# Two fp32r parts in two row groups instead of three bf16 parts, with the twelve steps of an attention unit reordered

## The chip, the cores and the metric

One core of one Trainium2 chip runs the whole kernel. The metric is the device time of one execution in microseconds; the kernel before has a median of 1388.84 us over 3 runs. Engines are named as in the profile: PE (TensorE, matmuls), PEld (its weight loads), DVE (VectorE), ACT (ScalarE), POOL (GpSimd) and SP (SyncE, which here only issues DMAs). T, R and V below are this document's names for three kinds of matmul of the attention stage.

## What is computed

Two layers over x of shape (4, 1024, 256). The first one is layer norm, causal attention with 16 heads of size 16, and a mixture of 8 experts beside it; the second a recurrence and a gated feed-forward net. The change touches the attention of the first layer alone:

```python
q = jnp.einsum('bld,dhe->blhe', x, Wq)
k = jnp.einsum('bld,dhe->blhe', x, Wk)
v = jnp.einsum('bld,dhe->blhe', x, Wv)
a = jnp.einsum('bqhd,bkhd->bhqk', q, k) / Dh ** 0.5
a = jnp.where(mask, a, NEG_INF)          # causal
a = jax.nn.softmax(a, axis=-1)
o = jnp.einsum('bhqk,bkhd->bqhd', a, v)
```

The router of the experts takes hard choices, and all values are float32, so q·k is computed from several narrower parts of q and k whose products are summed.

## The kernel before

Four stages follow one another, each a block with a barrier: `build_project` (layer norm, router, q, k and v), `build_attend` (attention), `build_experts` and `build_finish`.

**Project.** The rows are taken in 8 chunks of 512. For each chunk n and each of 4 groups m of 128 columns of q and k, PE computes `qk` in PSUM from six fp32r matmuls (`query_key`), ACT rounds it into the first bf16 part (L444), DVE takes the rest (L589), ACT rounds that into the second part (`mid`, L436) and POOL subtracts for the third (L319). SP stores the three parts to `qk_parts` in HBM (L277). POOL also makes the low parts of the next chunk's rows (`low_rows`, L310). Woven into the same loop, DVE searches one bit of the router's limit per m: L594, L596, L598, L572, L574, L578, with a small counting matmul (L375) in between. The tail of the stage ranks the tokens on DVE.

**Attend.** A unit is one batch row and four heads (a "quad" q); there are 16. `qst` and `kst` hold for each quad the parts of queries and keys stacked along the rows, as `TERMS` lists the products: six terms of 16 rows each make 96 rows, the four heads lie side by side in the free dimension. `load_term` fetches them from HBM, 12 DMAs and one for the values per unit, issued three units ahead at step 2 (`LOAD_NEXT`). Then:

- R: `row_tile`, 48 per unit. One matmul of 96 rows makes scores with queries in the partitions (L872, bank `score`, 3 buffers); DVE takes the row maximum, with the causal mask added (L979) or without (L983). They run one to two units ahead.
- `split_max` on DVE splits the negated maximum in three bf16 parts, six small steps; PE turns them (`turn_max`, L878) at step 9 (`TURN_MAX`), ACT copies them (L936), and SP writes them by three DMAs (L771) as rows 96 to 98 of `qst`, against rows of ones in `kst`. So the next matmul gives score minus maximum.
- T: 48 per unit, 4 in each of 12 steps. One matmul of 99 rows makes scores with keys in the partitions (L910, bank `scoreT`, 3 buffers), and ACT takes the exponential (L954). POOL clears the masked triangle (L838).
- V: `values`, four fp32 matmuls per step in four column groups of 17, two steps behind (L891). ACT copies the sums out twice per unit (L948).

PE issues in the order of `slot`: in each step four times T then R, with V after the third R. A T waits until the exponential three before it is done, an R until the maximum three before it is done, and step 0 until the rows with the maximum have landed. The 12 steps of a unit are (query half, key tile) in natural order, and the R tiles go head by head in the order of `HALVES`, so that wide and narrow ones mix in a step. A T has 512, 384, 256 or 128 columns, as has an R.

Of the kernel before, what the change touches and what calls it, by code (L numbers as in the profile page):

```python
# [17 lines left out]
F32 = mybir.dt.float32  # L18
F32R = mybir.dt.float32r
BF16 = mybir.dt.bfloat16  # L20
# [6 lines left out]
P = 128  # L27
# [10 lines left out]
PARTS = 3  # L38
# [9 lines left out]
TERMS = [(0, 0), (0, 1), (1, 0), (1, 1), (0, 2), (2, 0)]  # L48
# [31 lines left out]
def build_constants(nc, ctx, g):  # L80
# [5 lines left out]
    g.identb = sb("identb", [P, P], BF16)  # L86
    filled = ctx.enter_context(nc.semaphore("filled"))
    cut = ctx.enter_context(nc.semaphore("cut"))
    with nc.Block() as block:
        @block.gpsimd  # L90
        def _(pool):
            nc.gpsimd.memset(g.ident[:, :], 0.0).then_inc(filled, 1)
            nc.gpsimd.memset(g.identb[:, :], 0.0).then_inc(filled, 1)
            pool.wait_ge(filled, 2)
            for t in (g.ident, g.identb):
                nc.gpsimd.affine_select(out=t[:, :], in_=t[:, :], compare_op=ALU.not_equal, fill=1.0,
                                        base=0, pattern=[[-1, P]], channel_multiplier=1).then_inc(cut, 1)
            pool.wait_ge(cut, 2)
# [13 lines left out]
def build_project(nc, g, x, Wq, Wk, Wv, router_w):  # L112
# [6 lines left out]
    with ExitStack() as ctx:  # L119
# [31 lines left out]
        rest = two("rest", [P, CHUNK])  # L151
        parts = two("parts", [P, MC, PARTS, CHUNK], BF16)
# [56 lines left out]
        rest_done = sem("rest_done")  # L209
        mid_done = sem("mid_done")  # L210
# [41 lines left out]
        with nc.Block() as block:  # L252
            @block.sync
            def _(sp):
# [17 lines left out]
                for i in range(0, B):  # L272
                    for s in range(2):
                        n = i * 2 + s
                        for m in range(MC):
                            sp.wait_ge(lo_done, PRIME + n * MC + m + 1)
                            sp.dma_start(g.qk_parts[m // KC, :, (m % KC) * P:(m % KC + 1) * P, chunk(i, s)].rearrange(  # L277
                                "r p t -> p r t"), parts[s][:, m, :, :]).then_inc(stored[s], 16)
# [10 lines left out]
            def _(pool):  # L289
# [37 lines left out]
            def _(pe):  # L327
# [33 lines left out]
                def query_key(n, s, m):  # L361
                    pe.wait_ge(rest_done, PRIME + n * MC + m - 1)
# [31 lines left out]
                pe.wait_ge(rest_done, PRIME + 2 * B * MC)  # L394
# [7 lines left out]
            def _(act):  # L402
# [31 lines left out]
                def mid(n, s, m):  # L434
                    act.wait_ge(rest_done, PRIME + n * MC + m + 1)
                    nc.scalar.copy(parts[s][:, m, 1, :], rest[m % 2][:, :]).then_inc(mid_done, 1)  # L436

                def body(i, s, more):
# [12 lines left out]
                    mid(n, s, MC - 1)  # L451
# [7 lines left out]
            def _(dve):  # L459
# [120 lines left out]
                def body(i, s, more):  # L580
# [4 lines left out]
                    for m in range(MC):  # L585
                        done = 2 + (n * MC + m) * TRIALSTEPS
                        dve.wait_ge(hi_done, PRIME + n * MC + m + 1)
                        dve.wait_ge(lo_done, PRIME + n * MC + m - 1)
                        nc.vector.scalar_tensor_tensor(out=rest[m % 2][:, :], in0=qk[m % 2][:, :],  # L589
                                                       scalar=DH ** -0.5 if m < KC else 1.0,  # L590
                                                       in1=parts[s][:, m, 0, :], op0=ALU.mult,
                                                       op1=ALU.subtract).then_inc(rest_done, 1)
# [46 lines left out]
STEPS = [(qc, j) for qc in range(L // BANK) for j in range((qc + 1) * TPC)]  # L639
# [4 lines left out]
HALVES = [(3, 0), (0, 0), (7, 0), (6, 1), (4, 0), (1, 0), (5, 0), (5, 1), (7, 1), (2, 0), (6, 0), (4, 1)]  # L644
TILES = [(h, qt, half) for h in range(4) for qt, half in HALVES]
# [34 lines left out]
def build_attend(nc, g, wg, wu):  # L680
# [3 lines left out]
    with ExitStack() as ctx:  # L684
# [12 lines left out]
        qst = [sb(f"qst{q}", [STACK + MAXROWS, 4, L], BF16) for q in range(QUADS)]  # L697
        kst = [sb(f"kst{q}", [STACK + MAXROWS, 4, L], BF16) for q in range(QUADS)]
# [3 lines left out]
        maxrest = sb("maxrest", [P, 4, QT], F32)  # L702
        maxparts = sb("maxparts", [P, MAXROWS, 4, QT], BF16)
# [1277 lines left out]
```

## Time and profile before

| | |
|---|---|
| median of 3 runs | 1388.84 us (1386.01 to 1389.62) |
| the profiled execution | 1391.79 us, its span 1389.8 us, mean granted clock 0.951 |
| PE busy | 1234.7 us (89%) |
| DVE busy | 1006.8 us (72%) |
| ACT busy | 698.2 us (50%) |
| POOL busy | 359.7 us (26%) |
| project stage | 0 to 177 us |
| attend stage | 177 to 683 us, steps of the units from 235 us on |
| experts and finish | 683 to 1389.8 us |

Busy shares are averages over stages that have different limits. A matmul's end is modelled, so a "busy" PE need not be streaming all the time: the spacing between starts of matmuls tells more.

### The profile page before, as it was taken

Reading aid. Unit: us, or ns where it says so; the run is one execution under the profiler, and the core shown is the slowest. Engines: PE = TensorE matmul, PEld = TensorE weight load, DVE = VectorE, ACT = ScalarE, POOL = GpSimd, SP = SyncE. Lnnn points to the kernel's source line nnn. Section 1 sums busy time; section 2 is a strip of 40 time slices with the busy share of each in tenths; the row PEclk is TensorE's granted clock in tenths of the full one; section 3 lists DMA queues with packets and bytes.
Section 4 is the critical chain, followed back from the end, with each engine's and each line's share of the span. In section 5 each row is a group of like instructions: output and inputs, shape, how many; then the busy total and the mean of one; then the engine's idle time right before and its main releaser. Section 6 shows DMA issues by size and latency. Waiting matters only on the chain. (4 is left out here: it accounts for less than half of the span.)

```text
span 1389.8 us, 22947 instructions
## 1 busy us (share of the span) xinstructions
PE 1234.7 (89%) x8011; PEld 870.6 (63%) x8011; DVE 1006.8 (72%) x2544; ACT 698.2 (50%) x1462; POOL 359.7 (26%) x386
## 2 busy tenths in 40 slices
PE   6777636999999999999699999999986779999997
PEld 6666401333333333332299999999976768888887
DVE  7689977999999999985165556555662478888873
ACT  3355401777777778777544555354533333333332
POOL 1056461112211221387101000000041344444110
PEclk9999855999999999999799999999998799999999
DMA  8068899364565456512325324442232512222100
GB/s 298 2 146 173 174 144 178 41 90 64 78 88 86 64 81 89 95 48 61 92 97 204 121 78 159 167 174 91 101 125 68 152 31 61 69 69 69 39 16 31
DMA packets 110579, 139.55 MB, mean 100 GB/s; under 512 B 30772, under 2 KB 77558, under 8 KB 110464
## 3 DMA queue, kind: packets, MB, share of 16 engines
q1 hardware_dynamic: 103840, 123.65, 38.1%
q0 software_dynamic: 6144, 13.65, 3.9%
q10 hardware_dynamic: 480, 0.79, 0.4%
q8 instruction: 63, 1.03, 0.3%
q14 instruction: 52, 0.43, 0.1%
HBM read 92.68 MB, written 48.10 MB: 101 GB/s over the span
## 5 line engine op out<-in xcount | busy, mean ns | idle before, releaser
L954 ACT ACTIVATE probs<-scoreT 128x512 f32<-128x512 f32 (+3 forms) x768 | 326.1, 497 | 116.7 <-PE scoreT L910 110.7
L872 PE MATMUL score<-kst,qst 96*128 96x512 bf16 (+3 forms) x768 | 252.3, 345 | 28.5 <-DMA vst<-v_rows 22.3
L979 DVE CUSTOM_DVE_ANT_0 score<-score,queue 128x512 f32<-128x512 f32 (+3 forms) x512 | 246.2, 507 | 42.4 <-PE score L872 36.0
L910 PE MATMUL scoreT<-qst,kst 99*128 99x512 bf16 (+3 forms) x768 | 238.9, 333 | 12.2 <-issue 7.9
L910 PEld LDWEIGHTS scoreT<-qst,kst 99*128 99x128 bf16 x768 | 73.4, 98 | 196.7 <-ACT probs L954 138.5
L983 DVE TENSOR_REDUCE rowmax<-score 128x1 f32<-128x512 f32 x256 | 175.6, 686 | 8.5 <-PE score L872 8.5
L891 PE MATMUL outps<-probs,vst 128*17 128x512 f32 (+3 forms) x1536 | 162.3, 494 | 3.5 <-ACT outT L948 1.3
L838 POOL TENSOR_SCALAR_AFFINE_SELECT probs<-probs 128x512 f32<-128x512 f32 x128 | 81.6, 638 | 320.4 <-ACT probs L954 320.3
L1381 DVE TENSOR_TENSOR hlo<-hidden,hhi 128x320 fp32r<-128x320 f32 x128 | 81.7, 638 | 76.3 <-ACT hhi L1322 76.3
L872 PEld LDWEIGHTS score<-kst,qst 96*128 96x128 bf16 x768 | 75.9, 99 | 90.3 <-DMA vst<-v_rows 22.8
L1322 ACT CAST hhi<-hidden 128x320 fp32r<-128x320 f32 x128 | 58.9, 461 | 134.8 <-DVE hidden L1377 134.8
L1377 DVE TENSOR_TENSOR hidden<-act_out,ups 128x320 f32<-128x320 f32 x128 | 62.2, 486 | 56.6 <-ACT act_out L1318 34.6
L1220 POOL TENSOR_TENSOR state<-state,shares 128x1024 f32<-128x1024 f32 x8 | 19.2, 2399 | 292.3 <-DMA shares<-shares_t 292.3
L107 PE MATMUL yps<-split,fhhi 128*128 128x256 f32 x224 | 66.2, 295 | 21.1 <-DVE fhlo L1788 18.8
L1733 ACT CAST fhhi<-fhidden 128x512 fp32r<-128x512 f32 x48 | 29.8, 621 | 86.3 <-DVE fhidden L1865 86.3
L979 DVE DVE_READ_ACCUMULATOR2_ANT rowmax<- 128x1 f32 x512 | 72.6, 142 | 0.0
L1590 POOL DMA_INDIRECT answer<-answers,index x64 | 63.9, 999 | 23.5 <-issue 17.1
L818 POOL DMA_INDIRECT queues<-xn_all,slots x64 | 62.9, 983 | 15.7 <-issue 14.1
L891 PEld LDWEIGHTS outps<-probs,vst 128*17 128x17 f32 x1536 | 26.0, 96 | 63.4 <-ACT probs L954 48.7
L108 PE MATMUL yps<-split,fhlo 128*128 128x256 f32 x224 | 65.5, 293 | 0.0
L109 PE MATMUL yps<-split,fhhi 128*128 128x256 f32 x224 | 65.4, 292 | 0.0
L107 PEld LDWEIGHTS yps<-split,fhhi 128*128 128x128 f32 x224 | 45.1, 201 | 22.5 <-DVE fhlo L1788 19.5
(279 smaller groups left out, 3194.2 us busy)
## 6 DMA issues: line engine op xcount, KB each, us to landing
qk_parts<-parts SPq DMA_DIRECT2D x32, 384.0 KB, 2.9
qst<-qk_parts SPq DMA_DIRECT2D x96, 128.0 KB, 7.3
kst<-qk_parts SPq DMA_DIRECT2D x90, 128.0 KB, 7.9
fresh<-in_L_ffn_wg SPq DMA_DIRECT2D x8, 1024.0 KB, 7.3
fresh<-in_L_ffn_wu SPq DMA_DIRECT2D x8, 1024.0 KB, 9.4
raw<-in_L_ffn_wd SPq DMA_DIRECT2D x8, 1024.0 KB, 11.6
state<-attn_t SPq DMA_DIRECT2D x14, 512.0 KB, 3.9
queues<-zeros SPq DMA_DIRECT2D x10, 512.0 KB, 7.3
```

Source lines behind the costliest of these rows:

```text
L107: nc.tensor.matmul(out, left[0], right[0], start=first, stop=False)
L108: nc.tensor.matmul(out, left[1], right[0], start=False, stop=False)
L109: return nc.tensor.matmul(out, left[0], right[1], start=False, stop=last)
L838: nc.gpsimd.affine_select(out=tile, in_=tile, compare_op=ALU.is_ge, fill=0.0, base=0, pattern=[[0, 4], [1, P]], channel_multiplier=-1).the ...
L872: nc.tensor.matmul(bank[:, 0:width], qst[q][0:STACK, h, qt * P:(qt + 1) * P], kst[q][0:STACK, h, k0:k0 + width], start=True, stop=True).th ...
L891: mm = nc.tensor.matmul(outps[32 * h:32 * h + VW, off:BANK], vst[q][:, j, h * VW:(h + 1) * VW], probs[s % 3][:, h, off:BANK], start=j == 0 ...
L910: nc.tensor.matmul(scoreT[m % NTURNED][:, off:BANK], kst[q][:, h, j * P:(j + 1) * P], qst[q][:, h, qc * BANK + off:(qc + 1) * BANK], start ...
L954: nc.scalar.activation(probs[s % 3][:, h, off:BANK], scoreT[m % NTURNED][:, off:BANK], ACT.Exp).then_inc(exp_done, 1)
L979: nc.vector.tensor_tensor_reduce(out=bank, in0=bank, in1=causal[:, BANK - width:BANK], scale=1.0, scalar=-3e38, op0=ALU.add, op1=ALU.max, ...
L983: nc.vector.tensor_reduce(top, bank, AX.X, ALU.max).then_inc(max_done, 1)
L1381: nc.vector.tensor_tensor(hlo[:, f, cols], hidden[n % 2][:, :], hhi[:, f, cols].bitcast(F32), ALU.subtract).then_inc(hlo_done, 1)
L1590: nc.gpsimd.indirect_dma_start(answer[k][s][:, t, :], None, g.answers, bass.IndirectOffsetOnAxis(ap=index[s][:, k, t:t + 1], axis=0)).then ...
```

## The change

- `PARTS` goes from 3 bf16 to 2 fp32r parts, `TERMS` from six to three. A head's stack is then 48 rows, 50 with the two rows of the maximum. In project ACT's `mid` and POOL's third part go, the second part is DVE's own result, written as fp32r.
- `qst` and `kst` become [128, 2, 1024] fp32r. Heads 0 and 2 lie in rows 0 to 49, heads 1 and 3 in rows 64 to 113. A unit's load is again 12 DMAs of 128 KB and one for the values.
- The order of heads in a step is 0, 2, 1, 3 for T and 1, 3, 0, 2 for R, so a T and the R behind it lie in different row groups.
- `STEPS` and `HALVES` are reordered: wide and narrow steps alternate, and the four R tiles of a step have the width of its T tiles. A 128-wide matmul is widened to 256 columns (`NARROW`).
- `split_max` has 3 steps instead of 6; the maximum's rows take 4 DMAs (2 parts, 2 row groups) instead of 3, of float32.
- The rows of ones come by 16 small DMAs on ACT's queue instead of memsets on DVE (2) and POOL (2).

```diff
-PARTS = 3
+PARTS = 2
-TERMS = [(0, 0), (0, 1), (1, 0), (1, 1), (0, 2), (2, 0)]
+TERMS = [(0, 0), (0, 1), (1, 0)]
...
                 def body(i, s, more):
                     n = i * 2 + s
-                    for m in range(MC):
-                        if 1 <= m <= KC and more:
-                            low_rows(n + 1, i + s, 1 - s, m - 1)
-                        pool.wait_ge(mid_done, PRIME + n * MC + m + 1)
-                        nc.gpsimd.tensor_tensor(parts[s][:, m, 2, :], rest[m % 2][:, :], parts[s][:, m, 1, :],
-                                                ALU.subtract).then_inc(lo_done, 1)
+                    if more:
+                        for c in range(KC):
+                            low_rows(n + 1, i + s, 1 - s, c)
...
-                        if m:
-                            mid(n, s, m - 1)
...
-                        nc.vector.scalar_tensor_tensor(out=rest[m % 2][:, :], in0=qk[m % 2][:, :],
+                        nc.vector.scalar_tensor_tensor(out=parts[s][:, m, 1, :], in0=qk[m % 2][:, :],
...
-STEPS = [(qc, j) for qc in range(L // BANK) for j in range((qc + 1) * TPC)]
+STEP_ORDER = [(0, 2, 1, 3), (0, 1, 2, 5, 3, 6, 4, 7)]
+STEPS = [(qc, j) for qc in range(L // BANK) for j in STEP_ORDER[qc]]
...
-HALVES = [(3, 0), (0, 0), (7, 0), (6, 1), (4, 0), (1, 0), (5, 0), (5, 1), (7, 1), (2, 0), (6, 0), (4, 1)]
-TILES = [(h, qt, half) for h in range(4) for qt, half in HALVES]
+HALVES = [(3, 0), (1, 0), (7, 1), (0, 0), (4, 0), (5, 1), (2, 0), (4, 1), (5, 0), (6, 0), (7, 0), (6, 1)]
+TURNED_HEADS = (0, 2, 1, 3)
+ROW_HEADS = (1, 3, 0, 2)
+TILES = [(h, qt, half) for qt, half in HALVES for h in ROW_HEADS]
+NARROW = 2 * P
+GROUP = 64
+PAIRS = 2
...
-        qst = [sb(f"qst{q}", [STACK + MAXROWS, 4, L], BF16) for q in range(QUADS)]
-        kst = [sb(f"kst{q}", [STACK + MAXROWS, 4, L], BF16) for q in range(QUADS)]
+        qst = [sb(f"qst{q}", [P, PAIRS, L], F32R) for q in range(QUADS)]
+        kst = [sb(f"kst{q}", [P, PAIRS, L], F32R) for q in range(QUADS)]
...
+        def rows_of(h, count):
+
+            return slice(GROUP * (h % 2), GROUP * (h % 2) + count), h // 2
...
-                    nc.tensor.matmul(bank[:, 0:width], qst[q][0:STACK, h, qt * P:(qt + 1) * P],
-                                     kst[q][0:STACK, h, k0:k0 + width], start=True, stop=True).then_inc(score_done, 1)
+                    wide = max(width, NARROW)
+                    part, pair = rows_of(h, STACK)
+                    nc.tensor.matmul(bank[:, 0:wide], qst[q][part, pair, qt * P:(qt + 1) * P],
+                                     kst[q][part, pair, k0:k0 + wide], start=True, stop=True).then_inc(score_done, 1)
...
-                            nc.tensor.matmul(scoreT[m % NTURNED][:, off:BANK], kst[q][:, h, j * P:(j + 1) * P],
-                                             qst[q][:, h, qc * BANK + off:(qc + 1) * BANK],
+                            low = min(off, BANK - NARROW)
+                            part, pair = rows_of(h, STACK + MAXROWS)
+                            nc.tensor.matmul(scoreT[m % NTURNED][:, low:BANK], kst[q][part, pair, j * P:(j + 1) * P],
+                                             qst[q][part, pair, qc * BANK + low:(qc + 1) * BANK],
                                              start=True, stop=True).then_inc(scoreT_done, 1)
...
-                    split = {FIRST_TILES - 1: [[], [], [], [0]], FIRST_TILES: [[1], [2], [3, 4, 5], []]}.get(s)
+                    split = {FIRST_TILES - 1: [[], [], [], [0]], FIRST_TILES: [[1], [2], [], []]}.get(s)
```

## Rows read from the trace of the kernel before

**Rows 1.** The page's row of the TensorE clock, 40 slices of 34.7 us.
```profile
PEclk9999855999999999999799999999998799999999
```

**Rows 2.** Busy time by stretch; columns: us, busy and count by engine, clock, DMA, GB/s.
```profile
66.00:165.00 99.00, 77.95 (x410) 63.23 (x410) 89.69 (x223) 49.49 (x78) 56.41 (x46) 0.98 0.74 159
177.00:193.70 16.70, 0.02 (x1) 0.02 (x2) 7.43 (x3) 0.00 (x0) 12.85 (x9) 0.50 0.97 127
...
235.10:643.30 408.20, 402.08 (x2816) 137.81 (x2816) 371.52 (x1256) 313.89 (x755) 118.26 (x159) 0.99 0.50 77
```

**Rows 3.** Timeline of PE, steady units: start us, us, engine, line, operation, tiles, shape.
```profile
404.96 0.41 PE L891 MATMUL outps<-probs,vst 128*17 128x128 f32 x8
405.31 0.34 PE L910 MATMUL scoreT<-qst,kst 99*128 99x384 bf16 x1
...
417.53 0.38 PE L910 MATMUL scoreT<-qst,kst 99*128 99x512 bf16 x1
417.75 0.33 PE L872 MATMUL score<-kst,qst 96*128 96x384 bf16 x1
...
418.13 0.38 PE L872 MATMUL score<-kst,qst 96*128 96x512 bf16 x1
418.44 1.05 PE L891 MATMUL outps<-probs,vst 128*17 128x512 f32 x8
419.43 0.39 PE L910 MATMUL scoreT<-qst,kst 99*128 99x512 bf16 x1
...
422.81 0.22 PE L878 MATMUL small<-identb,maxparts 128*96 128x128 bf16 x1
...
450.35 0.22 PE L878 MATMUL small<-identb,maxparts 128*96 128x128 bf16 x1
```

**Rows 4.** The same view, PE and DVE, of the first unit's R tiles alone.
```profile
200.10 0.29 DVE L979 CUSTOM_DVE_ANT_0 score<-score,queue 128x128 f32<-128x128 f32 x1
200.35 0.70 DVE L979 CUSTOM_DVE_ANT_0 score<-score,queue 128x512 f32<-128x512 f32 x1
...
205.53 5.61 PE L872 MATMUL score<-kst,qst 96*128 96x512 bf16 x12 [0.23 <-DVE rowmax L979]
...
211.37 5.61 PE L872 MATMUL score<-kst,qst 96*128 96x512 bf16 x12 [0.23 <-DVE rowmax L979]
```

**Rows 5.** The same view, DVE: the last of the six steps of `split_max`.
```profile
219.08 0.18 DVE L1010 CAST maxparts<-maxrest 128x32 bf16<-128x32 f32 x1
```

**Rows 6.** The same view of PE: fp32r matmuls of 512 columns, back to back.
```profile
1200.04 0.40 PE L107 MATMUL gate_bank<-xhi,split 128*128 128x512 f32 x1
1200.27 0.40 PE L108 MATMUL gate_bank<-xhi,split 128*128 128x512 f32 x1
```

**Rows 7.** The same view: eight fp32 transposes of 128 columns, full clock.
```profile
19.61 1.95 PE L339 MATMUL turned<-ident,fresh 128*128 128x128 f32 x8
```

**Rows 8.** Timeline of SP's queue, and its landing times: the rows of the maximum.
```profile
423.99 1.78 SPq L771 DMA_DIRECT2D qst<-maxturned  x3
...
DMA to landing us min/median/max: 1.8/1.9/14.2
```

**Rows 9.** Timeline of the project loop, DVE and POOL.
```profile
118.66 0.69 DVE L589 SCALAR_TENSOR_TENSOR rest<-qk,parts 128x512 f32<-128x512 f32 x1 [0.16 <-ACT parts L444]
120.91 0.69 DVE L589 SCALAR_TENSOR_TENSOR rest<-qk,parts 128x512 f32<-128x512 f32 x1
121.46 1.17 POOL L319 TENSOR_TENSOR parts<-rest,parts 128x512 bf16<-128x512 f32 x1 [2.44 <-ACT parts L436]
121.81 0.84 DVE L596 TENSOR_SCALAR bit<-bit 128x8 int32<-128x8 int32 x1
130.71 0.69 DVE L589 SCALAR_TENSOR_TENSOR rest<-qk,parts 128x512 f32<-128x512 f32 x1
```

**Rows 10.** Landing of the first unit's maximum rows, issued at 220.0; then the first T.
```profile
DMA to landing us min/median/max: 13.8/13.8/14.2
...
235.12 0.58 PE L910 MATMUL scoreT<-qst,kst 99*128 99x512 bf16 x1 [7.85 <-issue]
```

More of the change, by code:

```diff
@@ L92, in _ @@
             nc.gpsimd.memset(g.ident[:, :], 0.0).then_inc(filled, 1)
[L93 to L98, printed above, removed]
+            pool.wait_ge(filled, 1)
+            nc.gpsimd.affine_select(out=g.ident[:, :], in_=g.ident[:, :], compare_op=ALU.not_equal, fill=1.0,
+                                    base=0, pattern=[[-1, P]], channel_multiplier=1).then_inc(cut, 1)
+            pool.wait_ge(cut, 1)
 BITS = 30
@@ L150, in build_project @@
                      for s in range(2)] for n in (2, 3)]
-        rest = two("rest", [P, CHUNK])
-        parts = two("parts", [P, MC, PARTS, CHUNK], BF16)
+        parts = two("parts", [P, MC, PARTS, CHUNK], F32R)
         vrow = two("vrow", [P, TPC, H, VW])
@@ L717, in build_attend @@
         causal = g.queue[:, 0:BANK // D, :].rearrange("p t d -> p (t d)")
+        ones = g.queue[0:PAIRS * L // P, BANK // D, 0:P]
         expert_in = [ctx.enter_context(nc.semaphore(f"expert_in{m}")) for m in range(2)]
@@ L770, in max_rows @@
                     for r in range(MAXROWS):
-                        sp.dma_start(qst[q][STACK + r:STACK + r + 1, :, :].rearrange("o h t -> o (h t)"),
-                                     maxturned[r * 4 * QT:(r + 1) * 4 * QT, :]).then_inc(max_in[q], 16)
+                        for a in range(2):
+                            row, first = GROUP * a + STACK + r, (2 * r + a) * PAIRS * QT
+                            sp.dma_start(qst[q][row:row + 1, :, :].rearrange("o h t -> o (h t)").bitcast(F32),
+                                         maxturned[first:first + PAIRS * QT, :].bitcast(F32)).then_inc(max_in[q], 16)
                 def slot(i, k):
@@ L853, in _ @@
                 pool.wait_ge(mask_cut, PRIME + 1)
-                for q in range(QUADS // 2, QUADS):
-                    nc.gpsimd.memset(kst[q][STACK:STACK + MAXROWS, :, :], 1.0).then_inc(ones_set, 1)
+                nc.gpsimd.memset(ones, 1.0).then_inc(ones_set, 1)
                 for n in range(EARLY):
@@ L955, in slot @@
                                                  ACT.Exp).then_inc(exp_done, 1)
-                            if s == TURN_MAX and h == 1 and exists(i, unit + 1):
-                                act.wait_ge(max_in[unit % QUADS], PRIME + 16 * MAXROWS * (row + 1))
+                            if s == TURN_MAX and n == 1 and exists(i, unit + 1):
+                                act.wait_ge(max_in[unit % QUADS], PRIME + 32 * MAXROWS * (row + 1))
                                 copy_max(u + 1)
@@ L966, in _ @@
                     load_term(act, 0, 0, 1, n)
+                act.wait_ge(ones_set, PRIME + 2)
+                for q in range(QUADS):
+                    for a in range(2):
+                        for r in range(MAXROWS):
+                            row = GROUP * a + STACK + r
+                            act.dma_start(kst[q][row:row + 1, :, :].rearrange("o h t -> o (h t)").bitcast(F32), ones).then_inc(ones_in, 16)
                 copy_max(0)
@@ L975, in row_tile @@
                     width = min(BANK, (qt + 1) * P - half * BANK)
-                    top, bank = rowmax[unit % 2][:, half, h, qt:qt + 1], score[t % NSCORE][:, 0:width]
+                    place = (h % 2) * PAIRS + h // 2
+                    top, bank = rowmax[unit % 2][:, half, place, qt:qt + 1], score[t % NSCORE][:, 0:width]
                     if half * BANK + width == (qt + 1) * P:
```

80 lines of the change are left out of this document (32 added, 48 removed).

## The prediction

> **What bounds the kernel now.** I read the page's slices first, for stages and clock [rows 1], then busy time by stretch [rows 2], then timelines. The long stretch is 235.1 to 643.3 us, 408 us in which T, R and V all run. PE is busy 98% of it, DVE 91%, ACT 77% [rows 2], so PE is the first suspect. A busy PE is modelled, so its work has to be built from starts. From one transpose of the maximum to the next, one unit, are 450.35 - 422.81 = 27.54 us [rows 3]. A bf16 matmul of 512 columns takes 0.22 us from start to start, that is one column per cycle of 2.4 GHz and about 5 ns. T and R of a unit stream 36,864 columns in 96 matmuls: 15.36 + 0.5 = 15.9 us. A V of 512 columns costs 0.09 us ahead of it (418.13 + 0.22 to 418.44) and 0.99 us to the next T; one of 128 columns costs 0.35 [rows 3]. That is 0.00167 us per column and 0.23 fixed; 12 steps with 4608 columns come to 7.7 + 2.8 = 10.5 us. PE's own work is thus 26.4 of 27.54 us, the rest short waits: PE bounds this stretch. It holds 176 of the 192 R steps (unit 0 and a third of unit 1 come before it), so 14.67 units, 404 us.
>
> What stands next behind PE is DVE. In the first unit, where R runs alone, PE waits for DVE and twelve tiles take 211.37 - 205.53 = 5.84 us [rows 4]: 48 tiles are 23.4 us. Six steps of `split_max` at 0.18 + 0.04 us [rows 5] add 1.3. DVE needs 24.7 us per unit. ACT needs 77% of 27.54, 21.2 us.
>
> **PE after the change.** Fp32r matmuls of 512 columns start 0.23 us apart [rows 6] where bf16 has 0.22, 0.449 ns per column. With the 128s widened to 256, T and R of a unit have 4864 columns x 4 heads x 2. One after another that is 38,912 x 0.449 ns = 17.5 us. Do a T and its R overlap, being in different row groups? No row shows row groups at work. The bounds: no overlap, 17.5 us, and full overlap, 8.7 us. The nearest row is V, which does the like with column groups: eight fp32 transposes of 128 columns need 1.95 us, 1.9 ns per column [rows 7], while V passes 4 x 384 more columns in 0.64 us, 0.42 ns [rows 3]. So four column groups do run at once. I take full overlap: 8.7 + 10.5 + 0.2 for a fp32 transpose (1.95 / 8) = 19.4 us of PE per unit.
>
> The Trainium skill, "TensorE: Matmul & The Clock Gate", section on packing small matmuls, reports four row tiles as 3.07 times as fast, not four; by that ratio two would give 1.53, T and R would take 11.4 us and PE 22.1, still under DVE's time below. No row here shows it; it is why rival A has no more than its chance.
>
> **DVE is then late.** Its tiles are the same 48: 23.4 us. Three steps of `split_max` go, each 0.22 us: 24.0 us per unit. That is the floor. Above it comes starvation: R is issued at most three tiles ahead, and while PE does V, DVE lives from these. Three wide tiles of some 0.6 us each (5.84 us for twelve of all widths, 0.70 for a 512 alone) last 1.8 us and cover V (1.08) and the next matmul's latency (0.38, [rows 3]). A tile of 128 columns takes DVE 0.25 us, 200.10 to 200.35 [rows 4]: three last 0.75 us, while V(256), 0.43 + 0.23, a T and the latency take 0.66 + 0.12 + 0.3 = 1.1. There are two such steps, and the two of 256 columns lack about 0.05 to 0.2: 0.8 to 1 us in all. I take 24.8 us, with 24.0 and 26.2 as ends; 26.2 is halfway from DVE's floor to PE without any overlap, 28.2. Steady gain: 14.67 x (27.54 - 24.8) = 40 us, ends 52 and 20.
>
> **The new wait chain of the maximum.** From PE's transpose to SP's first DMA 1.18 us pass (423.99 - 422.81), the three issues take 0.59 each, landing 1.9 after the issue [rows 3, 8]. With four DMAs: 1.2 + 1.8 + 1.9 = 4.9 us until step 0 may start. Between them lie, at DVE's pace, half a wide step, a 256, a wide and half a 128 step, at 0.64, 0.34 (an estimate between its neighbours in width) and 0.25 us per tile: 1.3 + 1.4 + 2.6 + 0.5 = 5.8 us, less 0.3 for the split ahead of it. It fits by 0.6 us, at no cost. If it did not, T, R and V all stand behind the wait on PE, and DVE starves. SP's queue holds 13 loads, 16 stores and these 4 per unit, some 15 us of issue, one more than before, in 24.8.
>
> **Project.** Four steps m take 130.71 - 118.66 = 12.05 us; one that nothing disturbs takes 2.25 (118.66 to 120.91), so four could take 9.0 [rows 9]. The difference is DVE held up by POOL: at 121.81 L596, on 8 columns, takes 0.84 us, longer than L589 on 512, and ends as POOL's L319 does (121.46 + 1.17, 121.81 + 0.84). The 32 L319 go, 16 low-part subtractions stay, now two in a row. Against the gain stands DMA: it is busy 74% of the loop at 159 GB/s [rows 2], and stores grow from 384 to 512 KB per m, 2.1 to 2.6 MB per cycle. At the present bytes per busy time a cycle then needs 12.3 us; if it is the packet count that matters (1 KB packets become 2 KB, fewer of them), 9 or less. Ends for the stage: +2 and -12 us over 8 cycles. I take 4 us gained (11.5 us per cycle), since both limits sit near the present pace. ACT's 32 `mid` casts go too, beside DVE's work: nothing.
>
> **The start of attend.** The first T waits until 235.1 us, 15 us after the DMAs of the maximum were issued, as they land only 13.8 us later [rows 10]: the loads of four units are ahead of them, at 127 GB/s with all DMA engines busy [rows 2]. Bytes are the same, packets double to 4 KB, and neighbouring DMAs alternate between rows 0 to 47 and 64 to 111. If that doubles the rate, step 0 starts as soon as DVE is through, 16 us earlier; if nothing changes, 0. DVE's and POOL's memsets of ones go, under the wait for loads: nothing; the 16 DMAs of ones on ACT's queue lie there too. I take 4 us, near the lower end, as the busy engines [rows 2] say bytes count.
>
> The Trainium skill, "SBUF — State Buffer", section on issuing two DMAs to hit both halves, measured only 6% more for one at partition 0 beside one at 64; by that the gain here would be about 3 us. No row before shows such a pair.
>
> **What costs nothing.** The last 1.3 units (643 to 683 us) have no R: T becomes 0.02 us longer, under ACT. Experts and finish are untouched.
>
> **The sum.** 40 + 4 + 4 = 48 us. The profiled execution took 1391.79 us, span 1389.8; it is 2.95 above the median. 1391.8 - 48 = 1343.8, on the median 1340.8: I say 1341.
>
> **Rivals.**
> A. *Pairs do not overlap.* Different row groups may share the way out through the same 128 columns, each T and R with its own wait. Then PE has 17.5 + 10.5 + 0.2 = 28.2 us per unit, some 0.4 of waits more: 28.6 against 27.54, 16 us lost in 14.67 units; with 8 gained elsewhere, 1397, slower. For it: no row shows row groups. Against: column groups overlap [rows 3, 7]. It decides once T and R together take over 17.0 us, which makes up for the 8 us, so only with next to no overlap. Chance 0.13.
> B. *Overlap, but DVE is fed badly:* late maximum rows, or weight loads of fp32r that hold up the narrow pairs. 26.2 us per unit: 20 + 8 us gained, 1361. Chance 0.2.
> C. *The clock falls.* PE is to wait more than now, and the granted clock could drop to its level of 1.2 GHz, as in slices 5 and 6 counted from 0 [rows 1], where R ran alone and waited for DVE. The streams, 8.7 + 7.7 us per unit, would take twice that: 35.8 us per unit, 121 us lost, 1502 if throughout. Against: in the project loop PE waits too and the clock is 0.98 [rows 2]. Chance 0.04.
> D. *DMA speeds up with 4 KB packets, DVE never starves:* 52 + 16 + 8 = 76 us, 1313. Chance 0.08.
> The forecast, 0.52, its own range 1322 to 1360. What is left, 0.03, is near no change. The range from 1313 to 1378 leaves out A, C and the rest. Faster 0.8, same 0.03, slower 0.17; 0.3% is what a measurement of this kernel can tell from no change.
>
> **What would show it.** Steps right: T and R starting within 0.1 us of each other with equal widths; L878 24.8 us apart; DVE busy over 95% of the steady stretch and PE waiting for `rowmax`; V unchanged at 1.08 us. Wrong: T and R starts 0.23 us apart (A), idle PE ahead of step 0 until a landing of `maxturned`, or DVE idle in the 128-wide steps (B), a clock under 0.9 (C). Project: L596 long only beside L310, the four steps in 11.5 us. First T near 227 us.

## The result, and the profile after

| | before | after |
|---|---|---|
| median | 1388.22 us (4 runs) | 1441.35 us (4 runs, 1435.83 to 1445.22) |
| profiled execution, its span | 1391.79, 1389.8 us | 1445.22, 1443.5 us |
| mean granted clock | 0.951 | 0.887 |

The ratio is 1.0381, interval 1.0347 to 1.0414: 3.8% slower, where 3.4% faster was forecast. Some executions of a kernel fall into a slower state at a lower clock; medians here and below are over all executions, ratios over the others. The page of the kernel after, busy time and clock in slices of 36.1 us:

```profile
PE 1282.8 (89%) x8011; PEld 940.1 (65%) x8011; DVE 1002.1 (69%) x2494; ACT 686.7 (48%) x1430; POOL 314.2 (22%) x351
...
PEclk7599656999789997896569999999999689999999
```

Beside [rows 1] the clock has dips inside the steady units (slices 10, 11, 15 and 16, counted from 0) and a longer one behind them (18 to 20). The low slices 0 and 1 lie in the first 70 us of the project stage; e12 and e14 below show them too, e3 and e6, with the same code there, don't, and the first `parts` of DVE starts at 65.5 us here, at 65.8 in e6, so nothing is put down to them. Busy time by stretch (columns as in [rows 2]); the two in the middle are two units, from one transpose of the maximum to the next, the last is the 1.3 units without R:

```profile
66.00:155.00 89.00, 72.28 (x399) 59.62 (x399) 80.57 (x212) 31.61 (x44) 17.71 (x14) 0.98 0.88 213
...
187.70:214.00 26.30, 24.56 (x48) 13.08 (x48) 24.70 (x80) 0.00 (x0) 8.96 (x10) 0.50 1.05 226
...
339.14:368.02 28.88, 27.11 (x195) 12.44 (x194) 25.87 (x84) 21.37 (x52) 5.09 (x8) 1.00 0.50 76
368.02:403.34 35.32, 34.26 (x194) 14.49 (x194) 26.11 (x84) 21.59 (x52) 5.10 (x8) 0.71 0.41 62
...
677.70:735.00 57.30, 51.01 (x208) 15.44 (x207) 1.10 (x5) 28.52 (x68) 17.49 (x22) 0.50 0.11 32
```

The same view of one unit of the kernel before:

```profile
312.62:340.17 27.55, 27.30 (x195) 9.34 (x194) 25.34 (x87) 21.09 (x52) 5.08 (x8) 1.00 0.57 79
```

At full clock a unit is now 28.88 us, not 27.55 and not the forecast 24.8; neither DVE (90%) nor ACT (74%) is full in it, and PE's 94% is of the kind that need not be streaming. A unit with a stretch at 1.2 GHz takes 30 to 36 us. Where do the 53.7 us more of span come from? The second transpose of the maximum comes at 250.23 us (257.53 before), the last at 680.96 (645.55):

- up to the second transpose: -7.3 us;
- fourteen units: 430.7 against 388.0, +42.7. Of it 14 x 1.33 = 18.6 at full clock, the other 24.1 is nearly all the clock (e3 below, the same kernel at a clean clock, takes 405.1 for the fourteen, 25.7 less);
- behind the last transpose: 762.5 against 744.2, +18.3; 18.1 of it up to the first load of the experts (`raw`, issued at 737.57 and at 684.05 before), T at 1.2 GHz throughout.

Do the pairs overlap? Timeline of PE, one step at full clock, T is L909, R is L870, V is L888:

```profile
343.69 0.50 PE L909 MATMUL scoreT<-qst,kst 50*128 50x512 f32 x1
343.69 0.49 PE L870 MATMUL score<-kst,qst 48*128 48x512 f32 x1
...
344.02 0.28 PE L909 MATMUL scoreT<-qst,kst 50*128 50x256 f32 x1
344.03 0.28 PE L870 MATMUL score<-kst,qst 48*128 48x256 f32 x1
...
344.88 0.38 PE L909 MATMUL scoreT<-qst,kst 50*128 50x256 f32 x1 [0.28 <-ACT probs L954]
...
345.38 0.63 PE L888 MATMUL outps<-probs,vst 128*17 128x256 f32 x8
```

T and R start together, as forecast; but the fourth T behind a V has no free bank until the exponential of the first is done, and starts 1.19 us after it (343.69 to 344.88); the next V comes behind it. Waits by engine in the unit from 339.14 us, then in the one of before (from 312.62); columns: us in total, times, longest us:

```profile
...
PEld scoreT L909 <- ACT probs L954: 11.8, 20, 0.9
ACT probs L954 <- PE scoreT L909: 7.9, 13, 1.1
DVE score L986 <- PE score L870: 2.3, 5, 0.5
```

```profile
...
PEld scoreT L910 <- ACT probs L954: 8.1, 16, 0.9
ACT probs L954 <- PE scoreT L910: 6.7, 11, 1.2
...
DVE score L979 <- PE score L872: 1.7, 4, 0.5
```

PE waits for ACT and ACT for PE, in turns. The project loop came as forecast: one cycle of four m takes 132.53 - 120.78 = 11.75 us (12.05 in [rows 9], 11.5 forecast), and what is late in it is DVE beside the two L304 of POOL that now follow each other (operations of 0.17 us take 1.27 and 1.20):

```profile
117.26 1.27 DVE L581 TENSOR_TENSOR limit<-limit,grow 128x8 int32<-128x8 int32 x1
118.56 1.20 DVE L556 TENSOR_TENSOR trial<-limit,bit 128x8 int32<-128x8 int32 x1
120.78 0.68 DVE L572 SCALAR_TENSOR_TENSOR parts<-qk,parts 128x512 fp32r<-128x512 f32 x1
...
132.53 0.68 DVE L572 SCALAR_TENSOR_TENSOR parts<-qk,parts 128x512 fp32r<-128x512 f32 x1
```

```profile
117.22 2.52 POOL L304 TENSOR_TENSOR split<-turned_all,split 128x512 fp32r<-128x512 f32 x2 [9.18 <-ACT split L423]
```

### The profile page after: what moved, and what is told of

Its sections match the earlier page's. It is cut to its first block and busy times, and to the rows that moved or that the text cites. A ratio compares the mean times of both kernels' runs of the same rounds, so it can differ in the third digit from the quotient of the medians.

```text
span 1443.5 us, 22829 instructions
## 1 busy us (share of the span) xinstructions
PE 1282.8 (89%) x8011; PEld 940.1 (65%) x8011; DVE 1002.1 (69%) x2494; ACT 686.7 (48%) x1430; POOL 314.2 (22%) x351
## 5 line engine op out<-in xcount | busy, mean ns | idle before, releaser
L954 ACT ACTIVATE probs<-scoreT 128x512 f32<-128x512 f32 (+3 forms) x768 | 330.6, 495 | 169.6 <-PE scoreT L909 165.3
L870 PE MATMUL score<-kst,qst 48*128 48x512 f32 (+2 forms) x768 | 294.6, 465 | 27.4 <-DMA vst<-v_rows 23.6
L909 PE MATMUL scoreT<-qst,kst 50*128 50x512 f32 (+2 forms) x768 | 270.0, 450 | 24.7 <-ACT probs L954 21.7
L909 PEld LDWEIGHTS scoreT<-qst,kst 50*128 50x128 f32 x768 | 138.4, 211 | 233.4 <-ACT probs L954 203.3
L986 DVE CUSTOM_DVE_ANT_0 score<-score,queue 128x128 f32<-128x128 f32 (+3 forms) x512 | 239.7, 515 | 68.9 <-PE score L870 67.5
L888 PE MATMUL outps<-probs,vst 128*17 128x512 f32 (+3 forms) x1536 | 190.2, 572 | 1.8 <-ACT outT L948 1.0
L870 PEld LDWEIGHTS score<-kst,qst 48*128 48x128 f32 x768 | 144.0, 209 | 58.6 <-DMA vst<-v_rows 24.1
L990 DVE TENSOR_REDUCE rowmax<-score 128x1 f32<-128x512 f32 x256 | 160.5, 684 | 23.7 <-PE score L870 22.4
L1365 DVE TENSOR_TENSOR qlo<-tps,qhi 128x256 fp32r<-128x256 f32 x40 | 16.1, 416 | 66.9 <-ACT qhi L1308 66.8
```

The lines of the kernel that those rows point to most:

```text
L870: nc.tensor.matmul(bank[:, 0:wide], qst[q][part, pair, qt * P:(qt + 1) * P], kst[q][part, pair, k0:k0 + wide], start=True, stop=True).then ...
L888: mm = nc.tensor.matmul(outps[32 * h:32 * h + VW, off:BANK], vst[q][:, j, h * VW:(h + 1) * VW], probs[s % 3][:, h, off:BANK], start=j == 0 ...
L909: nc.tensor.matmul(scoreT[m % NTURNED][:, low:BANK], kst[q][part, pair, j * P:(j + 1) * P], qst[q][part, pair, qc * BANK + low:(qc + 1) * ...
L954: nc.scalar.activation(probs[s % 3][:, h, off:BANK], scoreT[m % NTURNED][:, off:BANK], ACT.Exp).then_inc(exp_done, 1)
L986: nc.vector.tensor_tensor_reduce(out=bank, in0=bank, in1=causal[:, BANK - width:BANK], scale=1.0, scalar=-3e38, op0=ALU.add, op1=ALU.max, ...
L990: nc.vector.tensor_reduce(top, bank, AX.X, ALU.max).then_inc(max_done, 1)
```

## Experiments

Three things were to be told apart: the clock, the new order, and the time of a unit at full clock. "Unit" below is the spacing of the transposes at full clock. Kernels for which no ratio is given are read by the trace of one execution alone. The cuts of code show what the text names, with the rest left out.

**Order of the steps alone, in fp32r: e1.** `STEP_ORDER` and `HALVES` natural again, pairs kept, with widths of R mixed in a step.

```diff
-STEP_ORDER = [(0, 2, 1, 3), (0, 1, 2, 5, 3, 6, 4, 7)]
+STEP_ORDER = [(0, 1, 2, 3), (0, 1, 2, 3, 4, 5, 6, 7)]
...
-TILES = [(h, qt, half) for qt, half in HALVES for h in ROW_HEADS]
+TILES = [(ROW_HEADS[n],) + HALVES[4 * (k % 3) + (n + k // 3) % 4] for k in range(12) for n in range(4)]
```

> The changed kernel with the order of before: steps of a unit in natural order, the R tiles of a step mixed in width as before (heads still 1, 3, 0, 2, so each T and its R keep different row groups). In the changed kernel a unit at full clock takes 28.87 us and no engine is full. Theory O (the alternating order leaves ACT behind in wide steps and DVE dry in narrow ones): 27.0 us or less per unit at full clock. Theory P (the pairs themselves are dear, order does nothing): 28.9 within 0.3. The clock: theory C1 (it falls since PE's work per time has become too small) expects falls of about the same length, some 25 us lost in the units and 15 in the tail.

1468.56 us, ratio 1.053 [1.0484, 1.0576]; unit 28.20, which neither theory had: the order costs 0.67 us per unit, half of what the unit has more than before (1.33), and the clock falls still more:

```profile
PEclk7599655599889897978559999999999789999999
```

**T and R in the same row group: e2.**

```diff
-ROW_HEADS = (1, 3, 0, 2)
+ROW_HEADS = (0, 2, 1, 3)
```

> The changed kernel with R in head order 0, 2, 1, 3, so that a T and the R behind it lie in the same row group and cannot overlap. If overlap is what PE lives on, T and R of a unit need 17.5 us in place of about 14 (48 pairs at stream + 0.12 us), and a unit at full clock takes 31 to 32 us. If waits of ACT and DVE set the pace, it stays within 1 us of 28.87. The clock: theory C1 (work per time) expects it to fall less, since PE streams longer; if it falls as much, it isn't PE's share of time.

1617.48 us, ratio 1.152 [1.1456, 1.1586]. No unit of it is at full clock: the early ones take 44.3 us with 41.0 at 1.2 GHz, later ones 37.5 with 20.5, which on a line gives 30.8 us at full clock (an estimate), some 2 more than with overlap. Nothing overlaps, so PE streams longest of all, and yet the clock falls most. Rival C had the clock fall because PE waits; waiting alone does not explain this row, the number of rows in use at a time (48 or 50, not 98) could:

```profile
PEclk9999557555555557777855799999999979999999
```

**More rows: e3 and e6.** Rows 48 and on of each group are filled so that 62 (R) and 64 (T) are used, with zeros on the query side: the sums do not change. e3 does it on the kernel after, by DMAs; e6 on e1, by memsets.

```diff
-STACK = len(TERMS) * DH
...
+STACK = 62
```

> The changed kernel with 62 rows in place of 48 for R and 64 in place of 50 for T, the 14 more being zeros on the query side and plain numbers on the key side, loaded once by 16 DMAs. Pace of a unit at full clock: unchanged, 28.87, by every theory. The clock: if it goes by rows in use, it falls less and the total comes down by up to 40 us; if it goes by time in which PE streams, no change (within 0.5%).

> E1 (natural order, pairs kept) with 62 and 64 rows per group as in E3, the 14 extra rows set by memsets of DVE and POOL instead of 16 loads, so that the start of the units is not put off. If rows in use hold the clock up, no fall inside the units, 28.2 us each as in E1, and a total of 1388 to 1400. If E3's clock had another cause (its late start, the order), the falls of E1 come back and the total is near 1450.

e3: 1438.38 us, ratio 1.0342 [1.0311, 1.0373]; every steady unit is 28.86 us, none has a stretch at 1.2 GHz, but the 16 loads make the second transpose come 32 us late (282.1). e6: 1404.72 us, ratio 1.0102 [1.0081, 1.0122], unit 28.20, again none at 1.2 GHz up to 611 us; by the ratios some 60 us faster than e1, from which it differs by these rows alone. The page's rows, e3 and e6:

```profile
PEclk9999755799999999999869999999999689999999
```

```profile
PEclk9999756999999999998599999999998789999999
```

So in both pairs of kernels the falls inside the units go when 48 and 50 rows become 62 and 64. The rows are not the whole of it. With the same 62 and 64 rows but a longer unit, e7 below (29.14 us) still fell for 3.4 us in each of two steady units (30.58 and 30.31 us, clock 0.94), and e8 (34.3) for 24 us in each of two in its traced execution; e5 below streamed 48 rows for 15.4 us without a wait at a clock of 1.00 (22.50 to 37.94), though that is short. What else goes into it no run here separates: e7 and e8 have longer units with more waits, so rival C's cause isn't excluded. The rest of the search is made on e6, whose steady units are at full clock.

**Order alone, in bf16: e4.** The kernel before with the new order of steps and tiles.

```diff
-STEPS = [(qc, j) for qc in range(L // BANK) for j in range((qc + 1) * TPC)]
+STEPS = [(qc, j) for qc in range(L // BANK) for j in STEP_ORDER[qc]]
...
-TILES = [(h, qt, half) for h in range(4) for qt, half in HALVES]
+TILES = [(h, qt, half) for qt, half in HALVES for h in range(4)]
```

> The kernel before (three bf16 parts, 96 and 99 rows) with the step and tile order of the changed one, nothing else. PE's own work stays 26.4 us per unit. Theory O (the alternating order costs): above 27.55 us per unit, 28 to 28.5, some 10 us slower in all. If the order does no harm: 26.6 to 27.5. The clock stays at full speed in the units by theory C1.

1421.86 us, ratio 1.0224 [1.0206, 1.0242], unit 29.49: in bf16 the order costs 1.94 us per unit. A likely reason, not tested by itself, is that four wide tiles in a row fill the queues of DVE and ACT and four narrow ones empty them.

**Pairs by themselves: e5**, a block on PE alone ahead of the kernel before: 24 matmuls of each kind, no wait.

```diff
...
+                for n in range(24):
+                    nc.tensor.matmul(out[2 * (n % 2) + n // 2 % 2][:, :], r[(A, C)[n % 2], W], r[(A, C)[n % 2], :], start=True, stop=True)
...
```

> The kernel before with a block ahead of it in which PE alone runs 24 matmuls, each with its own weights load, of each of eight kinds, without waits: fp32r of 128 rows, of 48 rows in one row group, of 48 rows alternating between two row groups (orders A B A B and A B B A), at 512 and 256 columns, and the same in bf16. Read from the starts. Theory L (in a row group the next weights are not loaded behind the running matmul of the same group, and fp32r weights take some 0.11 us): pairs of 512 columns every 0.33 to 0.35 us, of 256 every 0.23; one group alone about the same per single matmul; bf16 pairs shorter by about half of that load. Rival (pairs are only held up by ACT and DVE in the kernel): pairs of 512 every 0.23 to 0.24 us, of 256 every 0.12.

Fp32r of 512 columns: 0.234 us each in one row group. In two row groups a pair takes 0.23 (30.36 to 30.59), one of 256 columns 0.156, and the first pair of a sequence 0.34 (27.42 to 27.76):

```profile
27.42 0.50 PE L135 MATMUL bench_out<-bench_r 48*128 48x512 f32 x1
...
27.76 0.39 PE L135 MATMUL bench_out<-bench_r 48*128 48x512 f32 x1
...
30.36 0.39 PE L135 MATMUL bench_out<-bench_r 48*128 48x512 f32 x1
...
30.59 0.39 PE L135 MATMUL bench_out<-bench_r 48*128 48x512 f32 x1
```

Two row groups are twice as fast at 512 columns, and theory L, pairs every 0.33 us or more, falls but for the first pair: pairs are not what is dear.

**V's place and one bank moved: e7, e8.** e7 puts V behind the fourth pair; e8 gives T four banks and R two.

```diff
-                        if n == 2 and s >= LAG and exists(i, unit):
+                        if n == 3 and s >= LAG and exists(i, unit):
...
-NSCORE = 3
-NTURNED = 3
+NSCORE = 2
+NTURNED = 4
```

> E6 with the values' matmuls behind the fourth T and R of a step instead of the third. If the unit is set by PE's own work (pairs at stream + 0.12, 24.8 us) plus waits for ACT around V, the place of V matters: 27 to 30 us per unit, either way; if by something else, 28.2 within 0.1.

> E6 with four buffers for T and two for R in place of three and three. If T's wait for the exponential three before it is what ends most of PE's idle time, the unit gets shorter, 26.5 to 27.7 us; if R's buffers feed DVE only just, DVE runs dry and it gets longer, over 29 us.

e7: 1418.85 us, ratio 1.0208 [1.0182, 1.0234], unit 29.14: V behind the fourth pair costs 0.9. e8: 1508 and 1534 us, unit 34.3 in the trace of the latter. A bank less for R costs 6 us per unit, though T has one more: R's round trip, from a matmul through DVE's maximum to the matmul that takes the same bank again, matters as T's through ACT does.

**Half the work left out: e9 to e12**, on e6. e9 leaves out half the columns of the exponential, e10 half of the maximum's, e11 both, e12 some of V's.

```diff
+                            end = BANK if u < 1 else (off + BANK) // 2
-                            nc.scalar.activation(probs[s % 3][:, h, off:BANK], scoreT[m % NTURNED][:, off:BANK],
+                            nc.scalar.activation(probs[s % 3][:, h, off:end], scoreT[m % NTURNED][:, off:end],
...
-                    top, bank = rowmax[unit % 2][:, half, place, qt:qt + 1], score[t % NSCORE][:, 0:width]
+                    part = width // 2
+                    top, bank = rowmax[unit % 2][:, half, place, qt:qt + 1], score[t % NSCORE][:, 0:part]
...
+                    first = max(off, BANK // 2)
...
-                                              probs[s % 3][:, h, off:BANK], start=j == 0,
+                                              probs[s % 3][:, h, first:BANK], start=j == 0,
```

> The padded kernel in natural order, from the second unit on with the exponential taken on the first half of a tile's columns only (the rest of probs keeps old values, so the output is not the attention). ACT's work per unit falls from 21.1 by some 7.9 us (9216 columns at 0.86 ns) and each exponential lands 0.07 to 0.21 us earlier. If the T-and-exponential loop sets the 28.2 us of a unit (theory S), it falls to about 25 us, where DVE is full. If DVE sets it (theory M), it stays within 0.5 us of 28.2. If PE's own serial order sets it with waits from both sides (theory O), 27.0 to 27.6.

> The same padded kernel with the row maximum taken over the first half of a tile's columns only (left out: the second half, so the maximum is another). DVE's work per unit falls from 24.9 to about 15 us (9216 columns at 1.08 ns). Theory M: the unit falls to 24 to 25 us. Theory S: it stays within 0.5 us of 28.2. Theory O: 26.5 to 27.4, as the waits of R for the maximum (1.5 us per unit) and their echo in T go.

> Both halvings in one kernel (left out: half the columns of the exponential and of the maximum). DVE and ACT then need some 15 and 13 us per unit, so PE's own work is left: pairs at 0.23 and 0.156 us as in the bench, V as before, 9 + 10.5 us. If pairs run in the kernel as in the bench once nobody is waited for, the unit is 20 to 21 us; if a pair costs 0.33 us there whatever is waited for, 24 us or more; if not even the halves help, V and what stands around it hold the unit.

> The same padded kernel with V on columns 256 to 511 of its bank only (left out: the sums of the other columns, which stay at their first value). V's columns per unit fall from 4608 to 2816, 3.0 us of PE at 0.00167 us per column. If PE's serial time counts in full (theory O), the unit falls by 2.5 to 3 us to 25.3 to 25.7. If DVE's time is the bound (theory M), it falls only to about 27.5; if the T-and-exponential loop (theory S), by 1 to 2 us, as T goes on sooner.

Units: 28.02, 27.26, 25.85 and 25.66 us. Taking 7 us from ACT (21.1 to 14.3) gives 0.2, taking 8 from DVE (24.8 to 16.9) gives 0.95, both together 2.4, while 3.0 us of V's columns give 2.5. So neither ACT nor DVE is a bound by its amount of work; V's time counts nearly in full. But the 25.85 us of e11 are far above the 20 to 21 of PE's own work. Busy time of a unit of e11:

```profile
299.00:324.85 25.85, 25.58 (x194) 10.73 (x193) 16.27 (x84) 14.24 (x52) 5.07 (x8) 1.00 0.54 86
```

PE "busy" 99%, with the others at 63% and 55%: by this row PE would be full.

**A fourth bank for T: e13 (e6), e14 (e11), e15 (the kernel before).** The transpose of the maximum takes a turn in T's banks and its own bank goes to T.

```diff
-NTURNED = 3
+NTURNED = 4
...
-        small = psum("small", [P, P])
...
+        def bank_of(u, m):
+            return scoreT[(u * (4 * NS + 1) + m + (m > 4 * TURN_MAX)) % NTURNED]
```

> The padded kernel in natural order with a fourth bank for T; R keeps its three, the maximum's transpose takes a turn in T's banks instead of a bank of its own. Theory W (three T in flight last as long as one round trip T, exponential, next T, 1.19 us, whatever T and R stream): the third T after V no longer waits, a step loses some 0.3 us where ACT allows it, and the unit falls from 28.2 to between 25.0 (DVE's 24.85 us of work) and 26.5. Theory X (pairs are dear on PE itself): 27.7 to 28.2, with the next T 0.33 us behind each pair.

> The same fourth bank with half the columns of the exponential and of the maximum left out. ACT and DVE then need 14.2 and 16.3 us per unit. W: the unit falls from 25.85 to 20.5 to 22.5 us, PE's own work (9.3 for pairs at the bench's pace, 10.5 for V, some starts). X: it stays above 24.5.

> The kernel before (bf16, natural order) with the fourth bank for T alone. W says that there too the round trip of 1.16 us stood beside PE's streams: the unit falls from 27.55 to between 26.4 (PE's own work as built in the prediction) and 27.0, the time to 1370 to 1382 us. X: PE was full, the unit stays at 27.3 or more, the time within 5 us of the kernel before.

Units 28.20, 25.84 and 27.37 us: theory W missed: one bank more for T alone gives nothing in fp32r and 0.18 in bf16. e13 is 1390.07 us, ratio 1.0 [0.9985, 1.0015], 15 us under e6 though its units are not shorter: behind 650 us it spends 24 us at 1.2 GHz, e6 55. e15 is 1383.22, ratio 0.996 [0.9941, 0.998].

**Whole units on PE alone: e16.** The block of e5 with T, R and V of whole units in their order and no wait; the transpose of the maximum (0.3 us) is left out.

```diff
+                sequence(2, False, 1)
+                sequence(2, True, 1)
+                sequence(2, True, 2)
+                sequence(2, True, 0)
+                sequence(1, False, 0)
```

> The kernel before with a block on PE alone ahead of it, which issues whole units of T, R and V without one wait: two units in bf16 as before (L-lines of the bench), two with fp32r pairs of 62 and 64 rows in natural order, two of the same with the values of two steps one after another, two of the pairs without V, one of bf16 T and R without V. Per unit at full clock, theory X (PE's own sequence is dear): bf16 26.0 to 26.4, pairs with V 24.5 to 25.8; with V in twos some 1.2 less, as half of the changes between pairs and V go (6 of 12, at 0.12 us behind a pair and 0.11 ahead of one); pairs alone 10 to 12. Theory W' (waits hold it): pairs with V 20 to 21.5, V in twos the same within 0.3, pairs alone 10 to 12.

Timeline of PE in the bench, L150 is T, L162 R, L140 V; the first line starts the bf16 units, 64.76 those with pairs, 65.66 and 86.65 are V of the first step in two units, 108.41 and 127.40 the same with V in twos; pairs alone run from 144.81 to 162.82 and bf16 T and R alone from there to 178.77:

```profile
12.03 0.38 PE L150 MATMUL bench_turned<-bench_b 99*128 99x512 bf16 x1
...
64.76 0.50 PE L150 MATMUL bench_turned<-bench_r 64*128 64x512 f32 x1
...
65.66 1.05 PE L140 MATMUL bench_sums<-bench_raw 128*17 128x512 f32 x8
...
86.65 1.05 PE L140 MATMUL bench_sums<-bench_raw 128*17 128x512 f32 x8
...
108.41 1.70 PE L140 MATMUL bench_sums<-bench_raw 128*17 128x512 f32 x16
...
127.40 1.70 PE L140 MATMUL bench_sums<-bench_raw 128*17 128x512 f32 x16
...
144.81 0.40 PE L150 MATMUL bench_turned<-bench_r 64*128 64x512 f32 x1
...
162.82 0.39 PE L150 MATMUL bench_turned<-bench_b 99*128 99x512 bf16 x1
...
178.77 0.28 PE L182 MATMUL bench_sums<-bench_b 48*128 48x256 bf16 x1
```

PE's own time per unit: bf16 (64.76 - 12.03) / 2 = 26.37 us, pairs with V 20.99, V in twos 18.99, pairs alone 9.0, bf16 T and R alone 15.95. Theory X falls: PE could do e6's unit in 21.0 us and takes 28.2, and some 5 us of the "busy" of e11 was not streaming.

What is in the 7.2 us? One step of e6 on PE (L916 T, L877 R, L895 V):

```profile
330.70 0.50 PE L916 MATMUL scoreT<-qst,kst 64*128 64x512 f32 x1
330.71 0.73 PE L877 MATMUL score<-kst,qst 62*128 62x512 f32 x2
...
331.89 0.49 PE L916 MATMUL scoreT<-qst,kst 64*128 64x512 f32 x1 [0.21 <-ACT probs L964]
332.02 0.50 PE L877 MATMUL score<-kst,qst 62*128 62x512 f32 x1
332.44 1.05 PE L895 MATMUL outps<-probs,vst 128*17 128x512 f32 x8
333.43 0.50 PE L916 MATMUL scoreT<-qst,kst 64*128 64x512 f32 x1
```

DVE and ACT at the start of that step:

```profile
331.27 0.69 DVE L1000 TENSOR_REDUCE rowmax<-score 128x1 f32<-128x512 f32 x1 [0.55 <-PE score L877]
```

```profile
331.24 2.07 ACT L964 ACTIVATE probs<-scoreT 128x512 f32<-128x512 f32 x4 [0.60 <-PE scoreT L916]
```

A step in the bench and one in the kernel before:

```profile
72.96 0.49 PE L150 MATMUL bench_score<-bench_r 64*128 64x512 f32 x1
...
73.70 0.39 PE L150 MATMUL bench_score<-bench_r 64*128 64x512 f32 x1
...
74.02 1.05 PE L140 MATMUL bench_sums<-bench_raw 128*17 128x512 f32 x8
```

```profile
412.12 0.39 PE L910 MATMUL scoreT<-qst,kst 99*128 99x512 bf16 x1
...
413.20 0.39 PE L910 MATMUL scoreT<-qst,kst 99*128 99x512 bf16 x1
...
413.74 0.41 PE L891 MATMUL outps<-probs,vst 128*17 128x128 f32 x8
```

From the first T behind a V to the next V: 1.62 us before, 1.06 in the bench, 1.74 in e6. The fourth T cannot start until the first has gone through ACT, 1.19 us, nor the fourth R until DVE has given its bank back (330.71 to 332.02, 1.31). While V runs, PE issues nothing for either, and both run dry (0.55 and 0.60 us). The fourth T starts 1.19 us behind the first in e6 and 0.74 in the bench (72.96 to 73.70); the rest lies between it and V, 0.55 against 0.32. A step thus costs a round trip, the last R and V one after another, whatever the pairs stream.

Over several units of each trace the mean of the twelve steps says where the gap is. From a V to the next T passes 0.77 us everywhere: before, in e6 and in the bench. From that T to the next V it is 1.58 us in e6, 1.38 in e11 and 0.97 in the bench, so 12 x 0.61 = 7.3 us, the whole gap, lies there. Before it is 1.52, and 1.42 in the bf16 units of the bench: there the eight matmuls of a step stream 1.33 us in the mean (15.95 / 12), about as long as the same round trip (412.12 to 413.20, 1.08 us, and in wide steps more), and so hid it.

**A fourth bank for R: e17 (e6) and e18 (e11).** R gets the bank of the transpose, T keeps three.

```diff
-NSCORE = 3
+NSCORE = 4
```

> The padded kernel in natural order with four banks for R and three for T (the maximum's transpose takes a turn in T's banks). Theory Y: both round trips, T by ACT (1.19 us) and R by DVE (1.31 us), each with three banks, stand in parallel between two V, and lengthening one alone leaves the other: the unit falls little, to 27.3 to 28.2 us. If R's banks alone were the hold, 25.0 to 26.5.

> Four banks for R, three for T, with half the columns of the exponential and of the maximum left out. T's round trip is then about 0.9 us, R's 1.06 no longer counts. Theory Y: the unit falls from 25.85 by some 0.1 to 0.2 us per step, to 23.3 to 24.9. If it stays at 25.85, neither round trip is what holds PE, and the 4.9 us stay open.

Units 27.32 and 25.16 us. The transposes of e17:

```profile
299.42 0.30 PE L891 MATMUL scoreT<-ident,maxparts 128*64 128x128 f32 x1
326.74 0.30 PE L891 MATMUL scoreT<-ident,maxparts 128*64 128x128 f32 x1
```

R's round trip was worth 0.9 us per unit, as theory Y has it; T's now stands alone. In the unit of e18 from 293.24 us PE's longest wait is still for ACT, and it has none for DVE:

```profile
...
PEld scoreT L927 <- ACT probs L976: 11.6, 23, 0.9
...
```

Its wide steps still have the fourth T 0.97 us behind the first, and from T to V pass 1.32 us in the mean. e17 takes 1383.06 us, ratio 0.9951 [0.9929, 0.9973]: with e15 (6.6 us) the only version with all of the work that is under the kernel before, by 4.9 us. Four banks for both were not tried: with V's that makes nine, where every kernel here has eight. So what of the 4.2 us between e18 and the bench is T's round trip is read from the timeline; no run takes it away.

## Why the prediction was wrong, by its own steps

1. *PE bounds the steady stretch, 26.4 us of own work.* The size was right (bench 26.37). The conclusion missed half: PE's stream stood beside a chain of nearly the same length, the round trips through ACT and DVE plus V. The 1.15 us of "short waits" were its sign.
2. *T and R overlap fully, 8.7 us, PE 19.4.* The overlap was right, 9.0 us; PE's sum was 20.99, and without the 0.2 of the transpose, which the bench leaves out, 1.8 more than said. With V the unit has 12.0 us beside the pairs where 10.5 were said, mostly at the twelve changes: the first pair behind V takes 0.34 us instead of 0.23. The Trainium skill, "TensorE: Matmul & The Clock Gate", section on packing small matmuls, has four row tiles 3.07 times as fast as one after another; by that ratio T and R of a unit would take an estimated 11.4 us. Measured are 9.0, and at 512 columns a pair costs what one matmul alone does (0.23 and 0.234 us), so two tiles ran 2.0 times as fast here.
3. *DVE is then late, 24.8 us per unit.* This step failed, and with it 40 of the 48 us. DVE's own work was near in size (24.0 said, 24.83 in e6; 25.87 with the new order). But DVE never became the bound: with 8 of its 24.8 us left out the unit fell by 0.95 only. Starvation was worked out for DVE alone, with PE free to issue; that R stands in PE's order behind T, and T behind ACT, was left out. It is the missing term: 28.88 us instead of 24.8, 14.67 x 4.1 = 60 us. Of it 0.67 per unit is the new order, which the prediction took at nothing beyond V's cover.
4. *The maximum's rows fit.* Right; from the first T on no wait of PE is for a landing.
5. *Project 4 us.* 7.2 gained by the last operation of DVE in the stage (169.73 against 176.97). The cycle is 11.75 against 11.5; the loop from its first to its last L572 gives 96.88 - 91.05 = 5.8, the more part of it in the first and last chunks.
6. *Start of attend 4 us.* 4.3 (the first T at 223.64 against 235.12, 11.5 in all with the project stage), by another way: the DMAs ran at 226 GB/s from 187.7 to 214.0 us instead of 196 from 193.7 to 220.0, the rows of the maximum landed in 2.4 us instead of 13.8, and then R tiles at 1.2 GHz were late until 223.6. The 6% that the Trainium skill, "SBUF — State Buffer", section on issuing two DMAs to hit both halves, has for one DMA at partition 0 beside one at 64 is less than these 15%, but packets doubled as well, so no run separates the two.
7. *The tail costs nothing.* It cost 18.1 us, and the clock is what was wrong, not T: from the last transpose to the first load of the experts take 56.6 us, against 38.5 before. All of the 56.6 are at 1.2 GHz; e6 takes 51.7 with 40 of them so, e3 46.7 with 26. On that line the 7.5 us of the kernel before would give some 40 (an estimate), so T itself costs 1 to 2.

Of the rivals, A fell (pairs start together), though its time, 1397 us, lies nearer to the measured one than the forecast does: that is no merit of it. B had the right kind of loss, PE badly placed to feed DVE, at 26.2 instead of 28.9. C was the second half of the answer and had 0.04: the clock took some 24 us in the units and the 18 behind them. Its counter-argument, the project loop, was of matmuls on 128 rows. Its cause, PE's waiting, is not enough by itself, as e2 streams more and falls further; the rows in use belong to it, and how the two act together is open.

Sum: 60 (unit) + 24 (clock) + 18 (tail) - 3.5 (start and project better) = 98.5, against 53.7 + 48 = 101.7. The other 3 lie in the first unit: from the first T to the second transpose pass 26.6 us, 22.4 before.

## What to carry to other kernels

- Before halving what an engine streams, measure the round trip of each of its ring buffers. If an engine issues T, T, T and then waits for the first to come back, the stream only has a price where it is longer than the trip: here 1.33 us of stream per step over 1.1 to 1.3 of trip, so that of the 0.58 us by which the stream shrank (to 9.0 / 12) next to nothing was to be had. A long instruction in the same order (V) adds to the trip here and does not hide it: 3.0 us of V less gave 2.5 (e12).
- A bench of the engine's own sequence without waits tells "full" from "busy". The busy share could not: 99% in e11, in a unit 4.9 us longer than the bench's.
- Take an engine's work away in an experiment before calling it the bound; two halvings that give 0.2 and 0.95 alone and 2.4 together are the mark of parallel chains.

## What the runs showed of the hardware that was not expected

- The granted clock went with the rows in use: with 48 and 50 rows in each of two groups it fell to 1.2 GHz inside units of 28.2 to 28.9 us, with one such group at a time (e2) still more, with 62 and 64 rows not in the steady units of e3 and e6. Rows of zeros were enough, worth about 60 us. With longer units it fell at 62 and 64 rows too (e7, e8).
- Fp32r weight loads take 0.19 us at full clock against 0.10 for bf16 (e5). A pair of 512 columns takes 0.23 us, so they hide behind it; one of 256 takes 0.156, where bf16, with the shorter loads, has 0.109.
- Two of V in a row cost 2.0 us less per unit than each by itself (20.99 to 18.99), where six changes between V and the pairs go.
